# Tanh units with the query as the activation's bias at a passage between two layers, and a norm taken block by block

### Which function is being tuned?

```python
# layer 0, for each image and head
attn = einsum('bijnd,bijnpqd->bijnpq', q, kn) + bias
a = softmax(attn over the 49 neighbours)
out = einsum('bijnpq,bijnpqd->bijnd', a, vn) @ proj_w + proj_b
y = x + out * gate
t = layernorm(y) * ln_g + ln_b
# layer 1, n = layernorm(t): the "second norm"
q = n @ Wt; k = n @ Wx
h = tanh(q[:, :, None, :] + k[:, None, :, :] + bh)
e = einsum('biju,u->bij', h, Wa[:, 0]) + ba
t = t + softmax(e) @ n
t = t + experts(layernorm(t))
```

### Which lines change?

Four things change:

- ACT may take a tile's tanh straight from the keys, with the query as the activation's bias, and no sum is made for it. It does so for all eight half tiles of units 0 and 4, for two of eight half tiles in units 1 to 3, and for one of four tiles in units 36 to 63. There POOL sums two tiles and half of the third, DVE the other half; before it was two tiles and half of the third and fourth for POOL, and the rest for DVE.
- The passage has no steps of its own any more (steps -5 to -1 go). The turned tokens of the first half are made one round earlier, VectorE copies the first keys, and the norms of blocks 4 to 7 share one chain of root steps.
- In steps 32 to 55 the first norm of later blocks and the second norm of earlier ones share a chain (blocks 8 to 13, 12 to 14, 14 and 15), and POOL applies them block by block, a step each. Block 15 is done by VectorE.
- The steps at which image 2's tokens, queries and keys are turned move: the second half's keys come four steps earlier.

The diff, cut to its core:

```diff
@@ -151,10 +151,9 @@
 BEGIN = dict(zip(range(RS, NR), [2, 4] + [6 + 3 * k for k in range(12)] + [42, 44]))
-FIRST = -5
 ROWS_STEPS = (3, 4, 5)
 ENTRY = 8
-KEYS_1, TOKENS_2, KEYS_2 = 1, 46, 47
+KEYS_1, TOKENS_2, KEYS_2 = 1, 50, 51
...
+BIASED = (0, CH // 2)
+HEAVY = range(36, T // 2)
 GROUP_AT = [n for n, g in enumerate(GROUPS) for _ in range(g.units)]
 FINAL = {g.block: n for n, g in enumerate(GROUPS) if g.half != 0}
...
 def sums_at(t):
-    gate = lambda u: FIRST if u < NEW_KEYS[1] else KEYS_1 if u < NEW_KEYS[2] else project_step(NB - 1) + 9
-    return [u for u in range(T) if max(u - DEPTH + 1, gate(u)) == t]
+    gate = lambda u: KEYS_1 if u < NEW_KEYS[2] else project_step(NB - 1) + 5
+    return [u for u in range(NEW_KEYS[1] + 1, T) if max(u - DEPTH + 1, gate(u)) == t]
+
+
+def own_tiles(u):
+
+    return 0 if u in BIASED else 6 if u < NEW_KEYS[1] else 3 if u in HEAVY else 8
+
+
+def pool_summed(u):
+
+    return u + 1 - sum(k <= u for k in BIASED)
+
+
+def dve_summed(u):
+
+    return max(0, u - NEW_KEYS[1])
 def leasts_before(n):
...
         END = T + 14
-        middle, late_rows = project_step(11), project_step(NB - 1)
-        SCALES = (FIRST + 3, FIRST + 4,
-                  middle + 2, middle + 8, late_rows + 1, late_rows + 4)
+        rows_8, rows_12, rows_14, rows_15 = (project_step(j) + 1 for j in (11, 13, 14, 15))
...
-        KEYS_NEEDED = [1, 2, 4]
+        KEYS_NEEDED = {BIASED[0] + 1: 1, BIASED[1] + 1: 2, T // 2: 4}
         def pool_part(u, n):
             g = GROUPS[GROUP_AT[u]]
             if g.half is not None:
                 return (0, HL) if n < 6 else (0, 0)
+            if u in HEAVY:
+                return (0, L) if n < 2 else (0, HL)
             if g.block < BPI:
                 return (0, L) if n < 2 else (0, HL)
             return (0, L) if n < 2 else (0, HL) if n == 2 else (0, 0)
...
                     lo, hi = pool_part(u, n)
-                    if lo < hi:
+                    if lo < hi and n < own_tiles(u):
                         last = nc.gpsimd.tensor_scalar(ring[u % DEPTH][:, at + lo:at + hi],
                                                        k4[:, img * L + k0 + lo:img * L + k0 + hi], q4[:, m:m + 1],
                                                        1.0, ALU.add, ALU.mult)
...
-            for t in range(FIRST, END):
+            key_query_sums(1)
+            key_query_sums(2)
+            normal_rows(2, 4, 6)
+            key_query_sums(3)
+            for t in range(KEYS_1, END):
                 p = query_block(t, 12)
                 if p is not None:
                     scatter(p)
                 for u in sums_at(t):
                     key_query_sums(u)
-                if t == FIRST + 2:
-                    normal_rows(2, 4, 7)
                 p = query_block(t, 6)
                 if p is not None:
                     normed(p)
-                if t == middle + 4:
-                    scale_rows(3, 8, 12)
-                if t == middle + 5:
+                if rows_8 + 2 <= t < rows_8 + 6:
+                    scale_rows(3, t - rows_8 + 6, t - rows_8 + 7)
+                if t == rows_8 + 6:
                     weigh_rows("lng", ALU.mult, 8, 12)
-                if t == middle + 6:
+                if t == rows_8 + 7:
                     weigh_rows("lnb", ALU.add, 8, 12, done=True)
-                if t == middle + 10:
-                    normal_rows(3, 8, 12)
-                if t == late_rows + 2:
-                    scale_rows(4, 12, NB)
-                    weigh_rows("lng", ALU.mult, 12, NB)
-                if t == late_rows + 3:
-                    weigh_rows("lnb", ALU.add, 12, NB, done=True)
-                if t == late_rows + 5:
-                    normal_rows(4, 12, NB)
+                if rows_12 < t <= rows_12 + 4:
+                    normal_rows(3, t - rows_12 + 7, t - rows_12 + 8)
+                if rows_12 < t <= rows_12 + 2:
+                    scale_rows(4, t - rows_12 + 11, t - rows_12 + 12)
+                if t == rows_12 + 3:
+                    weigh_rows("lng", ALU.mult, 12, 14)
+                if t == rows_12 + 4:
+                    weigh_rows("lnb", ALU.add, 12, 14, done=True)
+                if t == rows_14 + 1:
+                    scale_rows(5, 14, 15)
+                    weigh_rows("lng", ALU.mult, 14, 15)
+                    weigh_rows("lnb", ALU.add, 14, 15, done=True)
+                if rows_14 + 2 <= t < rows_14 + 4:
+                    normal_rows(4, t - rows_14 + 10, t - rows_14 + 11)
+                if t == rows_15 + 1:
+                    normal_rows(5, 14, 15)
             def weighted_bias(q):
...
-                    pe.wait_ge(n_ready, NG * RS)
+                turn_probs(rho, 1)
+                if rho == RS - 2:
+                    pe.wait_ge(n_ready, NG * (RS - 1) + 1)
                     turn_tokens(0, 0)
-                turn_probs(rho, 1)
                 if rho >= 2 and rho % 2 == 0:
                     spread((rho - 2) // 2)
                 if CHUNKS[kind_of(rho // 2)] > 2:
                     turn_probs(rho, 2)
+            pe.wait_ge(n_ready, NG * RS)
+            query_columns(0, 1)
             values(RS - 1)
-            query_columns(0, 1)
+            key_half(0, 2)
+            sums(BS - 1)
+            query_key_rows("wqe", 2, 3, q_done)
+            spread(BS - 1)
+            pe.wait_ge(pta_ready, chunks_before(RS) - RS)
+            query_key_rows("wqo", 2, 4, q_done)
+            project(BS - 1)
             pe.wait_ge(ptd_ready, RS)
-            pe.wait_ge(pta_ready, chunks_before(RS) - RS)
-            key_half(0, 5)
-            query_key_rows("wqe", 2, 2, q_done)
-            query_key_rows("wqo", 2, 3, q_done)
-            query_key_rows("wk", 2, 4, k_done)
+            query_key_rows("wk", 2, 5, k_done)
             def energies(t, half):
                 n = GROUP_AT[t]
...
                 for _ in range(n):
-                    nc.tensor.matmul(bank(3, 0, P), c_("ident"), c_("tri"), start=True, stop=True)
-
-            for t in range(FIRST, END):
+                    nc.tensor.matmul(bank(to, 0, P), c_("ident"), c_("tri"), start=True, stop=True)
+
+            for t in range(END):
+                if t == 1:
+                    keep_clock(16, 6)
+                if t == KEYS_1 + 1:
+                    pe.wait_ge(q_ready, 6)
+                    turn_tokens(1, 3)
+                    pe.wait_ge(k4_ready, 1)
+                    query_columns(1, 2)
+                    pe.wait_ge(k_ready, 3)
+                    key_half(1, 5)
                 rho = round_at(t, begin)
                 if rho is not None:
                     if rho == RPI:
...
-                    tokens_out(0, 0)
                 if rho + 1 < RS:
                     soften(rho + 1, (2, 3))
+                if rho == RS - 2:
+                    tokens_out(0, 0)
                 if CHUNKS[kind_of(rho // 2)] > 2:
                     turned(rho, 2)
-            heads_out(BS - 1)
             act.wait_ge(q4_done, 1)
             nc.scalar.activation(q4[:, 0:P], bank(1, 0, P), ACT.Identity, bias=c_("bh")).then_inc(q4_ready, 1)
-            keys_out(0, 5)
-            query_rows(1, 0, 0, 2)
-            query_rows(1, 0, 1, 3)
-            act.wait_ge(k_done, 3)
-            nc.scalar.activation(kT[:, 0:512], bank(4), ACT.Identity, bias=c_("bk")).then_inc(k_ready, 1)
+            heads_out(BS - 1)
             def hidden_units(t):
-                act.wait_ge(pool_sums, t + 1)
-                act.wait_ge(dve_sums, t + 1)
-                nc.scalar.activation(ring[t % DEPTH], ring[t % DEPTH], ACT.Tanh).then_inc(h_ready, 1)
+                tiles, own = tiles_of_unit(t), own_tiles(t)
+                if own < len(tiles):
+                    known = 1 if t < NEW_KEYS[1] else 2
+                    act.wait_ge(k4_ready, known)
+                    act.wait_ge(q4_ready, known)
+                    if t >= DEPTH:
+                        act.wait_ge(h_used, t - DEPTH + 1)
+                    for at, k0, keys, m, _, _ in tiles[own:]:
+                        last = nc.scalar.activation(ring[t % DEPTH][:, at:at + keys], k4[:, k0:k0 + keys], ACT.Tanh,
+                                                    bias=q4[:, m:m + 1])
+                if own:
+                    to = tiles[own][0] if own < len(tiles) else QPG * L
+                    act.wait_ge(pool_sums, pool_summed(t))
+                    if dve_summed(t):
+                        act.wait_ge(dve_sums, dve_summed(t))
+                    last = nc.scalar.activation(ring[t % DEPTH][:, 0:to], ring[t % DEPTH][:, 0:to], ACT.Tanh)
+                last.then_inc(h_ready, 1)
             def soften_main(p):
                 act.wait_ge(least_ready, FINAL[p] + 1)
...
@@ -1155,9 +1190,14 @@
                     nc.scalar.activation(pm[:, 0:HL], pmh[:, p % BPI, :], ACT.Exp, bias=nmin[:, :], scale=-1.0)
                 nc.scalar.activation(pm[:, lo:L], pm[:, lo:L], ACT.Exp, bias=nmin[:, :], scale=-1.0).then_inc(pm_ready, 1)
```

(166 more changed lines are left out.)

4 lines of the change are left out of this document (removed).

### What does the profiler show before the change?

The page is one execution under the profiler, slowest core; times in us unless marked ns, Lnnn a source line. Parts: engine busy times, 40 slices in busy tenths (PEclk is TensorE's granted clock), DMA queues, the critical chain, the costliest instruction groups (busy, mean ns, idle before and its releaser), DMA issues.

```text
span 712.1 us, 12354 instructions
## 1 busy us (share of the span) xinstructions
PE 548.5 (77%) x4512; PEld 272.0 (38%) x4512; DVE 516.3 (73%) x1442; ACT 571.3 (80%) x364; POOL 506.1 (71%) x588
## 2 busy tenths in 40 slices
PE   6997835999898969798939577676776666758994
PEld 3665621434343434354304122221231222237783
DVE  2677767877989797888865896977878778633456
ACT  3675637899999997999977999999999999920531
POOL 1002167997979778998998998989798798611474
PEclk9999975999999989899988899999999999977998
DMA  8600100100000000000800000000000000001400
GB/s 307 211 2 2 60 1 1 60 1 5 1 12 3 12 0 14 1 9 5 323 0 13 0 12 9 5 12 1 13 9 4 12 10 5 10 3 34 132 25 27
DMA packets 14108, 24.32 MB, mean 34 GB/s; under 512 B 1296, under 2 KB 11058, under 8 KB 13024
## 3 DMA queue, kind: packets, MB, share of 16 engines
q1 hardware_dynamic: 12640, 20.63, 8.5%
q0 software_dynamic: 1408, 2.91, 1.2%
HBM read 16.79 MB, written 7.37 MB: 34 GB/s over the span
## 4 chain that ended last, share of the span: by engine, by line
PE 32%; issue 21%; DVE 21%; ACT 17%; POOL 8%; DMA 1%; DVEq 0%; POOLq 0%; SPq 0%; ACTq 0%
ACT front L1148 15%; PE ps L895 9%; POOL front L581 5%; DVE front L1427 5%; PE ps L693 3%; PE ps L1056 3%; PE ps L1046 3%; PE ps L915 2%; DVE back L1236 2%; PE ps L722 2%; PE ps L741 2%; PE ps L732 1%; DVE back L1263 1%; POOL y_all L540 1%; PE ps L938 1%
## 5 line engine op out<-in xcount | busy, mean ns | idle before, releaser
L1148 ACT ACTIVATE front<-front 128x4096 f32<-128x4096 f32 x128 | 454.9, 3605 | 36.8 <-POOL front L581 24.9
L581 POOL TENSOR_SCALAR front<-k,q 128x1024 f32<-128x1024 f32 (+1 forms) x464 | 413.5, 908 | 42.3 <-PE ps L895 33.5
L895 PE MATMUL ps<-front,cst 128*32 128x512 f32 x2048 | 261.0, 630 | 80.4 <-ACT front L1148 73.5
L1427 DVE TENSOR_SCALAR front<-ps,q 128x512 f32<-128x512 f32 (+1 forms) x256 | 213.8, 878 | 22.0 <-PE ps L895 17.4
L895 PEld LDWEIGHTS ps<-front,cst 128*32 128x32 f32 x2048 | 55.9, 113 | 200.3 <-ACT front L1148 99.8
L1088 ACT ACTIVATE back<-back,mn 128x320 f32<-128x320 f32 (+1 forms) x128 | 62.4, 537 | 14.2 <-DVE mn L1236 14.2
L540 POOL TENSOR_SCALAR y_all<-y_all,mvs,lny 128x128 f32<-128x128 f32 x15 | 11.7, 786 | 74.2 <-DVEq L1392 58.9
L1236 DVE CUSTOM_DVE_ANT_0 back<-ps,back 128x320 f32<-128x320 f32 (+1 forms) x128 | 54.0, 469 | 12.5 <-PE ps L693 10.4
L1459 DVE COPY ptm<-ps 128x512 f32<-128x512 f32 x32 | 22.1, 692 | 38.2 <-PE ps L906 36.7
L693 PE MATMUL ps<-conv 32*128 32x320 f32 (+1 forms) x256 | 38.3, 477 | 4.9 <-DVE mn L1236 4.8
L1263 DVE COPY back<-ps 128x512 f32<-128x512 f32 x44 | 30.2, 686 | 7.5 <-PE ps L732 7.3
(11 more groups left out here) (146 smaller groups left out, 658.9 us busy)
## 6 DMA issues: line engine op xcount, KB each, us to landing
back<-in_w SPq DMA_DIRECT2D x2, 2048.0 KB, 10.8
xbuf<-rec SPq DMA_DIRECT2D x1, 2720.0 KB, 21.3
back<-in_top SPq DMA_DIRECT2D x2, 1024.0 KB, 6.2
back<-in_bottom SPq DMA_DIRECT2D x2, 1024.0 KB, 6.5
front<-xbuf SPq DMA_DIRECT2D x2, 720.0 KB, 7.0
back<-in_inner SPq DMA_DIRECT2D x1, 1280.0 KB, 10.6
back<-in_b SPq DMA_DIRECT2D x1, 1280.0 KB, 16.1
xT<-in_xT SPq DMA_DIRECT2D x4, 256.0 KB, 6.4
```

What stands on the lines that cost most here:

```text
L581: last = nc.gpsimd.tensor_scalar(ring[u % DEPTH][:, at + lo:at + hi], k4[:, img * L + k0 + lo:img * L + k0 + hi], q4[:, m:m + 1], 1.0, ALU ...
L895: last = nc.tensor.matmul(bank(to)[c * U:(c + 1) * U, :], c_("wa", U - QPG - QPG * row, 2 * U - QPG - QPG * row), ring[t % DEPTH][:, at:at ...
L1148: nc.scalar.activation(ring[t % DEPTH], ring[t % DEPTH], ACT.Tanh).then_inc(h_ready, 1)
L1427: last = nc.vector.tensor_scalar(ring[u % DEPTH][:, at + lo:at + keys], ps[:, base + k0 + lo:base + k0 + keys], q4[:, m:m + 1], None, ALU.add)
```

### How fast was the old version?

| | before |
|---|---|
| time, median of 3 runs | 715.55 us (713.8 to 718.07) |
| profiled execution, its own time | 713.9 us |
| its span | 712.1 us |
| busy: PE, ACT, DVE, POOL | 548.5, 571.3, 516.3, 506.1 us |
| first and last tanh of a unit start at | 105.1 and 623.6 us |
| ACT copies the first half of the keys to SBUF, ending at | 92.9 us |
| POOL sum of 512 columns, of 1024 columns, mean | 0.688, 1.114 us |
| DVE sum of 512 columns, of 1024 columns, mean | 0.746, 1.275 us |

### What was predicted before the run?

ScalarE was taken as the bound from the passage to the last tanh, idling for GpSimd's and VectorE's sums. 715.5 - 10 (passage) - 11 (units 36 to 63) = 694.5 us, said as 696 for a possible late step; range 690 to 704.

### Faster or slower?

Faster: a run takes 2.5% less time than it did.

| | before | changed |
|---|---|---|
| time, median of 4 runs | 715.56 us (713.8 to 718.07) | 697.5 us (696.31 to 699.14) |
| ratio of the times, 95% interval | | 0.9747 (0.9711 to 0.9783) |
| profiled execution, its span | 712.1 us | 697.3 us |
| busy: PE, ACT, DVE, POOL | 548.5, 571.3, 516.3, 506.1 us | 548.3, 578.0, 495.6, 476.0 us |

The kernel is 18.1 us faster. The two profiled executions differ by 14.8 us only: that of before is the fastest of its four, the changed kernel's the slowest of its four. Where the text counts microseconds within the traces, it counts towards 14.8, and what it counts there can differ by a few microseconds from the medians.

What follows compares the result with a forecast made beforehand.

Steps and rivals of the forecast that it cites:

- The passage: foretold 10 us: Passage up to unit 4: biased tanhs, one chain for four blocks and fewer VectorE sums gain 10 us.
- unit 0 foretold near 93: Start of the passage's tanhs: with biased tanhs unit 0 needs no sums and starts near 93, against 105.07 before.
- the second keys near 115: Passage: one root chain fewer and no VectorE sums for units 0 to 4 bring them near 115, against 121.83.
- the end of unit 4 near 120: End of the passage: unit 4 ends near 120, against 130.35 before; waits for keys may lose some gain.
- Units 36 to 63: foretold 11 us net: Units 36 to 63: most of ScalarE's 19.1 us GpSimd wait goes, less the split's price; net gain 11 us.
- the price of the split tanh: Units 36 to 63: some 0.2 us for each extra ScalarE operation, 28 x 0.2 = 5.6 us in all.
- I keep 3 us: Units 36 to 63: of ScalarE's waits, 19.1 us for GpSimd and 1.0 us for VectorE, 3 us stay.
- the shared chains may make a step late: Whole kernel: allowance for a step delayed by shared norm chains, the reason for saying 696 us, not 694.5.
- The spread of the norm's rows: Units 36 to 63: rows spread over steps, with fewer GpSimd sums, remove most of the idle time; no separate size.
- The strongest way to slower: Second keys no earlier, hanging on VectorE's chain, and shared chains stall late steps: near 724 us; slower 0.03.

### Why the prediction held its range, and where it missed

(The passage is the stretch between the last work on layer 0 of image 1 and unit 4, in which the layer-1 keys of that image come into being. A root chain is a row of small dependent VectorE operations that gives a norm's scale.)

The prediction was 696 us and the kernel took 697.5 us, but one term of its sum was too small and another far too large: by the medians the passage gave 2 us more than foretold and units 36 to 63 about 5 us less, and 1.5 us of that had been put aside beforehand. So the mechanisms were right in the main, and that the sum came so near was partly luck.

**What set the outcome.** Two parts carry the gain of 18 us. The new passage is worth about 12 us: with the split tanh and the old norms, adding the new passage took the kernel from 705.9 to 693.8 us, and in the traces unit 5 starts at 119.32 in place of 131.05 us. The split tanh in units 36 to 63 is worth 10 to 11 us: alone it took the kernel from 715.9 to 705.9 us, and taken out of the changed kernel it cost 11.2 us. The third part, the norms of blocks 8 to 15 taken block by block in shared chains, with the last keys turned earlier, takes 3.7 us back: with the old norms in its place the kernel took 693.8 us in place of 697.5 (the intervals of the two ratios to the kernel before, 0.9654 to 0.9717 and 0.9711 to 0.9783, just touch). In a row: 715.6 before, 705.9 with the split, 693.8 with the new passage too, 697.5 with the new norms as well.

**The passage: foretold 10 us, measured 11.7.** The prediction was that with biased tanhs unit 0 need not wait for sums, and that fewer chains and sums on VectorE bring the second keys sooner. That mechanism was right. Its places: unit 0 foretold near 93 and seen at 95.35, as the first keys came 2.4 us later than before (copied by 95.3, before 92.9), which no step of the prediction had looked for; the second keys near 115 and seen at 112.82; the end of unit 4 near 120 and seen at 118.62. Only the bias and the order together do it. With the biased tanhs alone unit 5 started 4.9 us earlier, with the order alone 3.8 us.

The prediction left out two things that may have given a part of the 11.7 us; no run isolates either. The first is TensorE's clock. Before, TensorE had idled 7.34 us ahead of 103.72, and between 96 and 131 us it was granted a mean of 0.61 of full speed (2.4 GHz), with the lower level, 0.50, throughout 106 to 120; in the changed kernel it was granted 1.00 in the same stretch, with energies from 100.41 on and, behind them, filling products that the diff adds (3.84 us in all). The stretch, first in the kernel before and then in the changed one (its length, then PE, PEld, DVE, ACT and POOL busy, then the granted clock, the DMA share and GB/s):

```profile
96.00:131.00 35.00, 18.21 (x100) 6.09 (x100) 25.78 (x78) 18.74 (x7) 28.08 (x42) 0.61 0.00 1
96.00:131.00 35.00, 30.42 (x224) 14.14 (x224) 26.57 (x85) 35.00 (x37) 30.60 (x44) 1.00 0.09 31
```

From the turning of the last tokens to the copied second keys it took from 117.12 to 122.52 before and from 109.58 to 113.51 after, so by these rows up to 1.5 us are that. The second is in one root chain of the passage. Before, its scratch lay in SBUF, and four of its operations took 0.62 to 0.63 us each while GpSimd was summing from SBUF; the others took 0.16 to 0.17 us:

```profile
97.50 4.02 POOL L581 TENSOR_SCALAR front<-k,q 128x512 f32<-128x512 f32 x6
...
98.92 0.62 DVE L129 TENSOR_SCALAR lnw<-lnh 128x3 int32<-128x3 int32 x1
...
101.57 0.16 DVE L139 SCALAR_TENSOR_TENSOR lny<-lnw,lny 128x3 f32<-128x3 f32 x1
```

In the changed kernel the scratch is in PSUM (`ps`), and no operation of the chains took more than 0.17 us, though GpSimd was summing from 95.42 to 103.44. That is up to 1.8 us.

**Units 36 to 63: foretold 11 us net, measured 3.7 us in the traces, and about 6 us by the medians (10.0 for the split less 3.7). This is the step that failed.** The prediction set the idle time that goes against the price of the split tanh. The price was well sized: 4.6 us more of ScalarE's work against the foretold 5.6. A tanh of 3072 columns took 2.757 us and one of 1024 took 1.139 us, against 3.608 us for 4096 at once; they start 3.69 us apart from unit to unit, before 3.51 us. The Trainium skill, ScalarE: Activation LUTs, states in the section What ACT_TABLE_LOAD costs, about 280 ns fixed for an activation with its bias as an operand, 0.833 ns an element, and some 93 ns of overlap. The trace agrees: (3608 - 2757) / 1024 is 0.831 ns, and the second operation costs 0.18 us, where 280 less 93 ns would be 0.19, an estimate from that page.

The term that was mis-sized is the idle time that stays: "I keep 3 us", and it was 11.8 us. GpSimd's share in it fell from 19.1 to 2.6 us, as foretold. But 7.2 us came anew, at one place: VectorE had two root chains in two successive steps, 11.7 us together, ahead of the minimum of a block's scores, which ScalarE needs. The prediction saw this route ("the shared chains may make a step late") and gave it 1.5 us. With the second of these chains put behind the minimum, and the last tokens and keys two steps later, the 7.2 us wait was gone and the kernel took 690.5 us, 7.0 us less than the changed one.

**The spread of the norm's rows was taken for a gain and was none.** The prediction put the end of GpSimd's waits down to fewer sums and to spread rows alike. With spread rows and no split ScalarE still waited 22.5 us for sums; with the split and rows four at a time the waits fell to 7.1 us. It was the half tile less for each unit. What the new order of the norms did bring was left out of the prediction's sum: the last keys. With the old norms, passage and split as changed, unit 64 waited 5.0 of the 8.5 us that ScalarE waited for sums, for keys copied at 369.92 us; in the changed kernel, with the keys turned four steps earlier, it waited for nothing. So the new norms took away 5.0 us there and brought 7.2 us for the minimum; and with the second chain behind the minimum the kernel was at 690.5 us (686.5 to 693.9), below the 693.8 us (690.4 to 694.2) with the old norms, though not clear of it.

**The strongest way to slower** supposed that the second keys depend on VectorE's chain and not on its sums. They depend on both: with all sums back in the new order they were 5.2 us later.

What stays open: how much of the loss is the two chains in a row and how much the place of the last tokens' turning, since the run that cured it moved both; and what the shared chain for blocks 4 to 7, its scratch in PSUM and TensorE's clock are each worth within the new order.

### What carries over to other kernels?

When one engine's sums feed another's function, let the function take the addend as its bias first where the consumer would stand idle (at the start, at new data), and then for just as much of each unit as brings the producer under the consumer's time; here 0.18 us more on ScalarE took 0.69 us off GpSimd. Before spreading or sharing small serial chains, add up what the in-order engine must do in each step against the step's length: two chains of 4 and 7 us in steps of 3.7 us made a wait of 7.2 us, although the engine as a whole had become less busy. In each step put what the bottleneck waits for ahead of work that only must be done a few steps later.

### What was not expected of the hardware?

A VectorE product of two SBUF operands, 128 x 128, took 2.88 us from 348.21, where the sum of the same shape behind it took 0.29 us. GpSimd ran three sums from SBUF meanwhile:

```profile
348.08 2.87 POOL L597 TENSOR_SCALAR front<-k,q 128x1024 f32<-128x1024 f32 x3
```

The product ended 0.14 us after them. It is part of the second chain ahead of the minimum, so up to 2.6 of the 7.2 us may be that. The same product took 2.89 us in the changed kernel with units 0 to 4 summed, 2.77 us in the one without split tanhs, and 0.88 us where the chain stood behind the minimum; in each it ended 0.13 to 0.14 us after the last of a row of GpSimd sums. The Trainium skill, SBUF — State Buffer, section Who interferes with whom, states that a VectorE instruction with two SBUF inputs contends with a GpSimd instruction that reads SBUF, and calls the lock on their shared port pair exclusive. The traces agree with that in kind; here the wait outlasted one GpSimd instruction and ended only with the last of a row. No run changes this overlap alone, so the cause is argued and not shown.
